# A graph-attention and mixture-of-experts kernel: three paired sums and two single sums in a step, in place of four paired sums

## What was changed

- The list has no empty items within it. Each step holds six items in three pairs of one tile each, and two single items. A tile's items are dealt to both streams, the paired and the single one, by counts that the start phase works out. `STEPS` falls from 208 to 202 a layer.
- A step makes five sums instead of four, in the same four banks, which are taken in turn over the steps; so each step has five additions to accumulators.
- The lag of the finished tiles is three turns of four steps instead of four.
- The two expert results of a node lie in adjacent rows of `back`, and the combine phase loads both with one DMA.

```diff
-PAIRS = (WINDOWS + NT - 1 + NT) // 2
-STEPS = -(-2 * PAIRS // (SETS * ST)) * SETS
+STEPS = -(-(WINDOWS + NT - 1) // (2 * ST)) * 2
 ITEMS = STEPS * ST
+PAIRED = 6
+UNITS = ((0, 1), (2, 3), (4, 5), (6,), (7,))
+HALVES = ((0, 1), (2, 3, 4))
...
+                    done.then_wait(ts(allowed[:, :], items_to[:, 1:2], PAIRED / 2.0 / ST, 0.5 / ST - 0.5, ALU.mult, ALU.add))
...
+                def pair_items():
+
+                    dve.wait_ge(excess_spread, 1)
+                    done.then_wait(tt(under[:, :], less[:, 0, :], kp.bank[4][0:NT, 128:128 + NT], ALU.mult))
+                    done.then_wait(nc.vector.tensor_reduce(least[:, 0:1], under[:, :], AX.X, ALU.min))
...
-    HALF = ST // PAIR // 2
-    LAG = 4
+    SUMS = len(UNITS)
+    LAG = 3
     PEELED = LAG + 1
-    PER_TURN = N // 50
+    PER_TURN = N // (STEPS // SETS)
...
                 def sum_rows(s, way, half):
 
                     pe.wait_ge(scaled, s * PIECES + half + 1)
-                    for m in range(half * HALF, (half + 1) * HALF):
-                        if not number(s) or s >= 1:
-                            pe.wait_ge(added, (s - 1) * 2 * HALF + m + 1)
-                        for n in range(m * PAIR, (m + 1) * PAIR):
-                            last = nc.tensor.matmul(sum_bank[m][:, 0:R], hit[:, way, n, :], rows[:, way, n, 0:R],
-                                                    start=(n == m * PAIR), stop=(n == (m + 1) * PAIR - 1))
+                    for m in HALVES[half]:
+                        if not number(s) or s * SUMS + m >= 4:
+                            pe.wait_ge(added, s * SUMS + m - 3)
+                        for n in UNITS[m]:
+                            last = nc.tensor.matmul(sum_bank[(way + m) % 4][:, 0:R], hit[:, way, n, :], rows[:, way, n, 0:R],
+                                                    start=(n == UNITS[m][0]), stop=(n == UNITS[m][-1]))
                     last.then_inc(summed, 1)
...
-                def add_sum(s, m, tiles):
+                    return [dve.snap(t_regs[unit[0]], min_val=0, max_val=NT) for unit in UNITS]
+
+                def add_sum(s, way, m, tiles):
                     t = tiles[m]
-                    if not number(s) or s * 2 * HALF + m > 0:
-                        dve.wait_ge(added, s * 2 * HALF + m)
-                    dve.wait_ge(summed, s * 2 + m // HALF + 1)
-                    nc.vector.tensor_tensor(kp.acc[:, t, 0:R], kp.acc[:, t, 0:R], sum_bank[m][:, 0:R], ALU.add
+                    if not number(s) or s * SUMS + m > 0:
+                        dve.wait_ge(added, s * SUMS + m)
+                    for half in range(2):
+                        if m == HALVES[half][0]:
+                            dve.wait_ge(summed, s * 2 + half + 1)
+                    nc.vector.tensor_tensor(kp.acc[:, t, 0:R], kp.acc[:, t, 0:R], sum_bank[(way + m) % 4][:, 0:R], ALU.add
                                             ).then_inc(added, 1)
...
                     if far:
                         make_hit(s + 2, later, 3)
+                    if follows:
+                        add_sum(s - 1, way - 1, 4, tiles)
                     if ahead:
                         for piece in range(PIECES):
                             scale_rows(s + 1, nxt, piece)
...
-                    for a in range(2):
-                        sp.dma_start(got[0:few(t), j, a, :], kp.back[bass.ds((t + a * NT + SLOT_TILES) * P, few(t)), :]).then_inc(got_in[j], 16)
+                    sp.dma_start(got[0:few(t), j, :, :],
+                                 kp.back[bass.ds((2 * t + SLOT_TILES) * P, 2 * few(t)), :].rearrange(
+                                     "(p a) d -> p a d", a=2)).then_inc(got_in[j], 16)
```

More of the change, by code:

```diff
@@ L51 @@
 BIG = 1.0e30
-ROUND = float(1 << 23)
+ROUND = float(3 << 22)
 SLOT_TILES = (2 * N + EXPERTS * (P - 1)) // P
@@ L224, in start_phase @@
         low = b.sb("low", [P, NT + 1], F32)
-        item = b.sb("item", [P, BLOCKS], F32)
+        single = b.sb("single_item", [P, 1], F32)
+        single_2 = b.sb("single_item_of_two", [P, ST - PAIRED], F32)
         below = b.sb("below", [rows, NT + 1, SPLIT], F32)
@@ L230, in start_phase @@
         length = b.sb("length", [NT, NT + 1], F32)
-        even = b.sb("even_length", [NT, NT + 1], F32)
+        half = b.sb("half_length", [NT, NT + 1], F32)
         key = b.sb("key", [NT, NT + 1], F32)
[L233 to L236, removed]
+        less = b.sb("less", [NT, 3, NT], F32)
+        rank = b.sb("rank", [NT, 1], F32)
+        items_to = b.sb("items_to", [NT, 2], F32)
+        most = b.sb("most_pairs_to", [NT, 2], F32)
+        allowed = b.sb("allowed_pairs", [NT, 1], F32)
+        excess = b.sb("excess", [NT, 1], F32)
+        excess_diag = b.sb("excess_diag", [NT, NT], F32)
+        under = b.sb("excess_under", [NT, NT], F32)
+        least = b.sb("least_excess", [NT, 2], F32)
+        paired = b.sb("paired_to", [NT, 2], F32)
+        single_to = b.sb("single_to", [NT, 2], F32)
+        place_of = b.sb("low_and_offsets", [NT + 1, 3], F32)
         tile_id = b.sb("tile_id", [NT, 1], F32)
         by_rank = b.sb("tile_by_rank", [NT, NT], F32)
-        item_row = b.sb("item_row", [NT, BLOCKS * P], F32)
         past = b.sb("item_past", [NT, BLOCKS * P], F32)
-        within = b.sb("item_within", [NT, BLOCKS * P], F32)
+        within = b.sb("item_within", [NT + 1, BLOCKS * P], F32)
         tile_f = b.sb("tile_f", [P, BLOCKS], F32)
@@ L282, in start_phase @@
         items_placed = b.sem("items_placed")
+        place_set = b.sem("place_columns_set")
+        excess_ready = b.sem("excess_ready")
+        excess_spread = b.sem("excess_spread")
         within_ready = b.sem("within_ready")
@@ L310, in start_phase @@
         place = lambda t: XSETS if t == NT - 1 else t % XSETS
+        by_step = lambda a, r: a[0:r, :].rearrange("t (s n) -> t s n", n=ST)
         with nc.Block() as block:
@@ L324, in _ @@
                                allow_small_or_imprecise_dtypes=True).then_inc(const_done, 1)
-                nc.gpsimd.iota(item[:, :], [[P, BLOCKS]], base=0, channel_multiplier=1,
-                               allow_small_or_imprecise_dtypes=True).then_inc(const_done, 1)
+                nc.gpsimd.iota(by_step(within, NT + 1)[:, :, 0:PAIRED], [[PAIRED, BLOCKS * P // ST], [1, PAIRED]], base=0,
+                               channel_multiplier=0, allow_small_or_imprecise_dtypes=True).then_inc(const_done, 1)
+                nc.gpsimd.iota(by_step(within, NT + 1)[:, :, PAIRED:ST], [[ST - PAIRED, BLOCKS * P // ST], [1, ST - PAIRED]],
+                               base=0, channel_multiplier=0, allow_small_or_imprecise_dtypes=True).then_inc(const_done, 1)
                 nc.gpsimd.iota(low_key[:, 0:NT], [[P, NT]], base=0, channel_multiplier=0,
@@ L334, in _ @@
                                allow_small_or_imprecise_dtypes=True).then_inc(const_done, 1)
-                nc.gpsimd.iota(item_row[:, :], [[1, BLOCKS * P]], base=0, channel_multiplier=0,
-                               allow_small_or_imprecise_dtypes=True).then_inc(const_done, 1)
                 nc.gpsimd.iota(kp.node[:, :], [[0, 1]], base=0, channel_multiplier=1,
@@ L342, in _ @@
                                allow_small_or_imprecise_dtypes=True).then_inc(const_done, 1)
-                nc.gpsimd.iota(kp.home[:, :], [[P, NT]], base=SLOT_TILES * P, channel_multiplier=1,
+                nc.gpsimd.iota(kp.home[:, :], [[2 * P, NT]], base=SLOT_TILES * P, channel_multiplier=2,
                                allow_small_or_imprecise_dtypes=True).then_inc(const_done, 1)
@@ L495, in rank_tiles @@
                                                                   ALU.mult, ALU.add))
-                    done.then_wait(ts(even[:, :], length[:, :], 0.5, 0.25, ALU.mult, ALU.add))
-                    done.then_wait(nc.vector.tensor_single_scalar(even[:, :], even[:, :], ROUND, ALU.add))
-                    done.then_wait(ts(even[:, :], even[:, :], -ROUND, 2.0, ALU.add, ALU.mult))
+                    done.then_wait(ts(half[:, :], length[:, :], 0.5, -0.25, ALU.mult, ALU.add))
+                    done.then_wait(nc.vector.tensor_single_scalar(half[:, :], half[:, :], ROUND, ALU.add))
@@ L499, in rank_tiles @@
+                    done.then_wait(nc.vector.tensor_single_scalar(half[:, :], half[:, :], -ROUND, ALU.add))
                     done.then_wait(ts(less[:, 0, :], key[:, 0:NT], key[:, NT:NT + 1], None, ALU.is_lt))
-                    done.then_wait(tt(less[:, 1, :], less[:, 0, :], even[:, 0:NT], ALU.mult))
-                    done.then_wait(nc.vector.tensor_reduce(rank[:, :], less[:, :, :], AX.X, ALU.add))
-                    done.then_wait(tt(end[:, :], rank[:, 1:2], even[:, NT:NT + 1], ALU.add))
@@ L503, in rank_tiles @@
-                    tt(place_of[:, 1:2], start[:, NT:NT + 1], rank[:, 1:2], ALU.subtract).then_inc(within_ready, 1)
+                    tt(less[:, 1, :], less[:, 0, :], length[:, 0:NT], ALU.mult)
```

(98 more changed lines are left out.)

## The computation

```python
def _gat_layer(x, src, dst, W, a_src, a_dst, b, heads, concat):
    h = (x @ W).reshape(n, heads, -1)
    al_s = jnp.einsum('nhf,hf->nh', h, a_src)
    al_d = jnp.einsum('nhf,hf->nh', h, a_dst)
    e = jax.nn.leaky_relu(al_s[src] + al_d[dst], NEG_SLOPE)
    m = jax.lax.stop_gradient(jax.ops.segment_max(e, dst, num_segments=n))
    ex = jnp.exp(e - m[dst])
    denom = jax.ops.segment_sum(ex, dst, num_segments=n)
    alpha = ex / (denom[dst] + 1e-16)
    out = jax.ops.segment_sum(h[src] * alpha[:, :, None], dst, num_segments=n)
    ...
x = x + _L0_gnn_ref(_layernorm(x), edge_index, ...)   # self loops, layer 1, elu, layer 2
x = x + _L0_ffn_ref(_layernorm(x)[None], ...)[0]      # softmax gate, top 2, gelu MLPs, weighted sum
```

## Baseline

| | before |
|---|---|
| time, median of 3 runs | 5760.61 us (5760.36 to 5762.37) |
| time of the profiled execution | 5761.53 us |
| its span, first to last instruction | 5759.8 us |
| TensorE matmul busy | 3240.7 us (56%) |
| VectorE busy | 2902.8 us (50%) |
| ScalarE busy | 1672.4 us (29%) |
| GpSimd busy | 3436.5 us (60%) |
| mean granted TensorE clock | 0.721 |

### Profiler output for the unedited kernel

The page is one execution under the profiler, slowest core; times in us unless marked ns, Lnnn a source line. Parts: engine busy times, 40 slices in busy tenths (PEclk is TensorE's granted clock), DMA queues, the critical chain, the costliest instruction groups (busy, mean ns, idle before and its releaser), DMA issues. The chain is left out here.

```text
span 5759.8 us, 71899 instructions
## 1 busy us (share of the span) xinstructions
PE 3240.7 (56%) x12879; PEld 2365.3 (41%) x12880; DVE 2902.8 (50%) x7388; ACT 1672.4 (29%) x3669; POOL 3436.5 (60%) x3727
## 2 busy tenths in 40 slices
PE   5545555555555555554465555555555555548994
PEld 4434444334334434443343343343334433335672
DVE  6545555555555555555454555555555555553344
ACT  3222222222222222222233333333333333321222
POOL 5666666666666666665666666666666666635422
PEclk7777667777666776666676777766777677769997
DMA  5444444444444444444444444444444444453324
GB/s 148 123 116 117 116 116 116 116 116 116 116 116 116 116 116 116 116 111 106 117 124 119 121 121 121 121 121 121 121 121 121 121 121 121 121 151 115 99 82 160
DMA packets 327512, 686.29 MB, mean 119 GB/s; under 512 B 78480, under 2 KB 154392, under 8 KB 327165
## 3 DMA queue, kind: packets, MB, share of 16 engines
q0 software_dynamic: 175456, 482.08, 32.1%
q1 hardware_dynamic: 151401, 203.05, 12.5%
q10 hardware_dynamic: 596, 0.53, 0.0%
HBM read 618.23 MB, written 75.11 MB: 120 GB/s over the span
## 5 line engine op out<-in xcount | busy, mean ns | idle before, releaser
L1084 POOL DMA_INDIRECT rows<-table,idx x3296 | 3116.2, 945 | 1817.4 <-issue 964.9
L1233 PE MATMUL bank<-rows,hit 128*128 128x260 f32 (+1 forms) x6656 | 2344.5, 513 | 1554.1 <-DVE acc L1343 800.4
L1233 PEld LDWEIGHTS bank<-rows,hit 128*128 128x128 f32 x6656 | 1624.9, 257 | 2034.6 <-issue 892.3
L1343 DVE TENSOR_TENSOR acc<-acc,bank 128x260 f32 (+1 forms) x1664 | 699.8, 421 | 1336.3 <-remote 715.2
L1116 ACT ACTIVATE arg<-arg 128x32 f32<-128x32 f32 (+1 forms) x416 | 91.0, 219 | 3303.9 <-DVE arg L1323 2459.2
L1330 DVE TENSOR_TENSOR rows<-rows,bank 128x1024 f32<-128x1024 f32 x832 | 975.0, 1213 | 54.2 <-ACT rows L1119 36.4
L1220 PE MATMUL bank<-du,hit_t 128*128 x3328 | 321.6, 181 | 761.7 <-DVE bank L1308 662.8
L1294 DVE TENSOR_TENSOR hit<-bank,dst_loc 128x256 f32<-128x256 f32 x1664 | 696.3, 419 | 90.2 <-issue 82.1
L1220 PEld LDWEIGHTS bank<-du,hit_t 128*128 128x128 bf16 x3328 | 256.8, 102 | 955.0 <-issue 869.7
L1308 DVE TENSOR_REDUCE bank<-bank 128x64 f32<-128x192 f32 (+1 forms) x416 | 118.9, 286 | 853.2 <-remote 731.3
L1110 ACT ACTIVATE hit_t<-gap,ones 128x1024 bf16<-128x1024 bf16 x416 | 477.6, 1148 | 46.2 <-issue 2.5
(11 more groups left out here) (256 smaller groups left out, 2127.7 us busy)
## 6 DMA issues: line engine op xcount, KB each, us to landing
loc<-loc_row SPq DMA_DIRECT2D x416, 256.0 KB
rows<-table,idx POOLq DMA_INDIRECT x3296
sent<-zeros SPq DMA_DIRECT2D x208, 66.3 KB
xe<-sent SPq DMA_DIRECT2D x106, 128.5 KB
got<-back SPq DMA_DIRECT2D x96, 128.0 KB, 3.6
fw<-in_L_ffn_W SPq DMA_DIRECT2D x16, 512.0 KB, 9.0
table<-acc POOLq DMA_DIRECT2D x49, 130.0 KB
table<-acc SPq DMA_DIRECT2D x49, 128.5 KB
```

Of the source, the lines that this page charges most:

```text
L1084: pool.indirect_dma_start(rows[:, way, n, 0:R], None, table, bass.IndirectOffsetOnAxis(idx[:, way, n:n + 1], 0)).then_inc(rows_in[way], 16)
L1233: last = nc.tensor.matmul(sum_bank[m][:, 0:R], hit[:, way, n, :], rows[:, way, n, 0:R], start=(n == m * PAIR), stop=(n == (m + 1) * PAIR - 1))
L1343: nc.vector.tensor_tensor(kp.acc[:, t, 0:R], kp.acc[:, t, 0:R], sum_bank[m][:, 0:R], ALU.add).then_inc(added, 1)
```

## A guess before measuring

The prediction took GpSimd's gathers to set the pace in the edge phases, with room on VectorE. It summed 5760.6 - 144 + 10 + 3 - 8 = 5622 us, range 5585 to 5700 us.

## Measured

The edit hardly moved the run time (+0.47%).

The changed kernel takes 5790.15 us (5779.84 to 5794.68, 8 runs) against 5761.03 us of the kernel before (5760.09 to 5764.94, 8 runs on the same chip). The ratio is 1.0047, 95% interval [1.0036, 1.0058]: slower by half a per cent, which is less than the 2% that would count as slower, where 5622 us was forecast. The profiled execution has a span of 5793.4 us at a mean granted clock of 0.729.

The account below looks back on a forecast made before the run.

Parts of the forecast that it names:

- 96 gathers fewer: Edge phases: six steps fewer in each layer, 12 x 8 gathers at 1.50 us each, take 144 us off the path.
- one more addition a step: Edge phases, VectorE: 0.42 us a step, some 1.7 us in a turn of four steps, held to fit VectorE's room.
- The fifth sum's wait: Edge phases: its bank frees only after the next step's rows are scaled; 1 to 2 us a step allowed.
- slack: VectorE's 10.42 us idle per four-step turn, said to cover 6 to 10 us more work; only 10 us charged overall.
- a misread row: Edge phases: VectorE's 10.42 us stand in one turn, read as waiting for the next step's gathered rows.
- The rival named in the prediction: Edge phases: 14 us more per turn exceeds VectorE's 10.42 us; compute sets pace, 360 us lost, about 5980 us; slower 0.08.
- The small terms: Outside the edge steps: longer item planning costs 3 us, fewer combine-phase loads give back 8 us.
- Planning the items: Item planning gets longer and may cost 3 us.
- one load of two adjacent rows a node in place of two loads: Combine phase: one load in place of two for each tile may give back 8 us.

## Looking back

### Why the prediction was wrong

The main cause: the change has five sums in a ring of four PSUM banks, so the last sum of a step needs the bank of the first sum of the same step, and waits for its addition, which VectorE makes only in the next step. In the kernel before each sum of a step had a bank of its own. Until the last sum is done the step's gathered rows can't be overwritten, so GpSimd's gathers start later, and they lie on the path that sets the time. This wait alone, put into the kernel before, costs 3.7% (6050.65 us against 5835.15 us). A fifth bank in the changed kernel, which takes away this wait and makes the other sums wait for an earlier addition again, brings 5585.47 us against 5764.37 us of the kernel before on that chip. Half a per cent of that comes from the attention weights, which had to leave their bank for it, as a control run with that alone showed (ratio 0.9951). Against that control the changed kernel with a fifth bank takes 0.9731, where the change takes 1.0047: the ring costs some 3.2%, about 180 us.

Point by point:

- That 96 gathers fewer are worth 144 us, at 1.50 us each, was about right. With the 202 steps of the changed kernel but four sums a step (a pair is summed into one tile where it can belong to two) the kernel takes 0.9716 of the time before, 162 us less on a chip where that one takes 5835.15 us; the combine phase has some 9 us of it (below).
- That one more addition a step costs next to nothing was right too. An additional VectorE operation of 257 columns in each step of the kernel before left the time at 0.9987 of it.
- The fifth sum's wait was seen, and priced at 10 us over the whole kernel, because 1 to 2 us a step would fit into "slack" of 10.42 us in which VectorE stood still each turn. This is the step that failed: the runs showed some 180 us for the ring, and 216 us for this wait alone in the kernel before. That the wait fits into VectorE's idle time says nothing of the engine that waits for the result: what it delays is the release of the row buffers to GpSimd. GpSimd's first gather of a step started within 1 us of the end of the sums that free its rows, after a wait of more than 1 us, in no step before the change and in 113 of 396 with it. GpSimd's waits put down to the summing matmuls went from 77.5 to 608.0 us, its waits for the matmuls and for remote events together from 841.6 to 1012.4 us. This rise of 171 us is of the size of the 168 us between the forecast and the measured time (5790 - 5622); that the two lie so close is partly chance, as there are also fewer gathers.
- Behind it stands a misread row. The 10.42 us before VectorE's reduction at 2052.51 us were taken as waiting for gathered rows. But in the program that reduction waits for `arg_ready`, VectorE's own count, and for `summed`; the wait for the rows belongs to the instruction behind it, which followed at once. GpSimd's next gather, which also waits for `summed`, started at 2053.30, 0.8 us later. The two engines were waiting for the same thing, TensorE's sums, so the path ran through the sums, and VectorE's pause was no slack in front of them. That the summing matmuls are shown as ended long before, by 2043.16 us, had hidden this.
- The rival named in the prediction had this wait as its cause, but let it overrun VectorE's room and priced it at 5980 us. The cause was right, and its form and size were not: it needed no engine to run out of room (VectorE was busy for 51% of the span), and it cost about 180 us and not 360.
- The small terms held. Planning the items made the first gather 2.1 us later (3 forecast). The phases behind the gathers became 11.0 us shorter, and the combine phase is 9.2 us of it, 62.2 us from its first load to the end instead of 71.4 (8 forecast): one load of two adjacent rows a node in place of two loads.

How the loss divides between the sums is not settled. With the first sum added before the next step's rows are scaled, the ratio falls from 1.0047 to 0.9889, about half of the way. What is left goes only with the fifth bank. In the trace of that kernel TensorE is hardly held in front of the fifth sum any more (269 us in place of 1004), but for 1629 us in front of the second. In the ring the second sum too waits for a later addition than before, one that VectorE makes behind a reduction which waits for TensorE's sums. The prediction didn't have this second wait at all.

The ends of matmuls need a word. In the kernel before, the summing matmuls ahead of the pause are these:

```profile
2036.66 2.02 PE L1233 MATMUL bank<-rows,hit 128*128 128x260 f32 x8
...
2041.14 2.02 PE L1233 MATMUL bank<-rows,hit 128*128 128x260 f32 x8 [1.59 <-issue]
```

The reduction and the gather need the increment of the first line, shown as done at 2038.68 us. Yet the reduction went on at 2052.51 and the gather at 2053.30, 13.8 and 14.6 us behind that end. The trace's record of semaphore events has two increments of `summed` at 2052.48 and 2052.63 us and none in the 17 us before. It isn't complete (349 of the layer's 416), but TensorE's two increments fit what the two engines waited for. The Trainium skill ("Perfetto Trace Analysis", section "Summary: the profiler window per engine type") says that for TensorE the profiler gives an estimated end. The trace agrees, in that the increments come 9 us and more behind both shown ends. What TensorE was held by in that time no row shows, and it stays open.

This is also why the fifth sum's wait isn't the 1 to 2 us of an addition behind a scaling, as the prediction had it. It is a way there and back: TensorE reports the first sums, VectorE adds the first, TensorE goes on. Where the report comes late the whole delay falls on the fifth sum: 7.7 us on average in the 130 steps where TensorE stood for more than 1 us in front of it, 1004 us together. GpSimd took over only a part of that. It stood for 600 us where its gather came directly behind the sums, but its other waits of more than 1 us in front of a step fell from 822 to 398 us. Over the kernel the loss is some 0.45 us a step (180 us over 404 steps).

### What to carry to other kernels

When a ring of buffers gets more users per step than it has members, follow the new dependence to whoever waits for the end of that step, here the gathers that reuse the rows, and price it on that engine. Look at every member of the ring, as each of its users now waits for a later release than before, and ask what that release itself waits for. Idle time of the engine that serves the ring is no measure of room. Look up in the program which counts an instruction waits for before its idle time is given a name: two engines that start again together may have been waiting for the same count, as here. Where a bank can be freed for the additional sum, as here, the fewer steps pay.

### What the runs showed of the hardware

- With the weights in SBUF both inputs of the row scaling are in SBUF. Gather instructions that fell on it took up to twice as long: of the 1082 that overlapped a scaling 313 took more than 1.1 us, of the other 2214 none, and in the kernel before none at all. The mean rose from 945 to 1015 ns. The gather line on the page of the control kernel, and the same line with the shortest, median and longest time in ns:

```profile
L1084 POOL DMA_INDIRECT rows<-table,idx x3296 | 3346.9, 1015 | 1559.4 <-issue 946.1
```

```profile
L1084 POOL DMA_INDIRECT rows<-table,idx x3296: 943/949/2002, 135.8 to 5084.8; - x194
```

  The longest was 1086 ns in the kernel before. The Trainium skill ("SBUF — State Buffer", section "Who interferes with whom") states that a VectorE `tensor_tensor` with both inputs in SBUF contends with GpSimd's reads. The trace agrees, by these lengths. The kernel was faster nonetheless, by half a per cent; why was not tried.
- TensorE's increments came much later than the shown end of its matmuls in places: at 2052.48 and 2052.63 us for ends at 2038.68 and 2043.16 us in the kernel before. VectorE stood for more than 3 us in front of an addition or a reduction 158 times between 250 and 2550 us there, 149 times in the changed kernel, and 74 times with the fifth bank.
- The fifth sum was given a whole bank, and not free columns of one. The Trainium skill ("PSUM — Partial Sum Buffer", section "PSUM bank collisions raise a hardware error") has two engines kept apart by bank and quadrant, not by address, so that by it free columns of a bank that VectorE reads at the time wouldn't do. No run here shows it.
